# Expert-weight scaling over two attention slots, and routed rows turned ahead of the fourth query/key group

## The edit

The scaling of the expert weights (`scale_pair`, on ScalarE in the middle slot) becomes two functions: the bias part and the second weight matrix are scaled in the first slot, the first weight matrix at the start of the last slot's weight work. In the middle slot the turn of the routed rows goes ahead of the fourth query/key group (`qk`, 4), and the gate goes ahead of the sixth (or, in a first slot, group 0) in the queue. ScalarE drains group 3 ahead of the square, and group 4 behind the copy of the turned tail. VectorE's row statistics go between the two parts of the turned rows. Two of the indirect sends of a quad move from the middle to the last slot.

```diff
             # fill_order
-                if nxt:
-                    order += [(st, "x", 2)] if i == 0 else [(st, "qk", 4)] if i == 1 else [(st, "v", 1)]
+                if nxt and i != 1:
+                    order += [(st, "x", 2)] if i == 0 else [(st, "v", 1)]
...
                     order += [("rows", quad_at(st, TURN), m) for m in range(2)]
+                if nxt and i == 1:
+                    order += [(st, "qk", 4)]
+                if quad_at(st, GATE) is not None:
+                    order += [("gate", quad_at(st, GATE))]
                 if nxt and i < 2:
                     order += [(st, "qk", 5 * i)]
-                if quad_at(st, GATE) is not None:
-                    order += [("gate", quad_at(st, GATE))]
...
-            room = 5 if st == NT else len(queue) if st > NT else (1, 6, 5)[st % 3]
+            room = 5 if st == NT else len(queue) if st > NT else (1, 4, 7)[st % 3]
...
             # ScalarE
-            def scale_pair(loaded, r):
+            def scale_bias(loaded, r):
...
                 act.activation(st[:, :, 768:1152], st[:, :, 768:1152], ACT.Copy, scale=WS)
+
+            def scale_w1(r):
+
+                st = stage_in[r]
                 for h in range(2):
                     act.activation(st[:, :, 384 * h:384 * h + 384], ...
...
                     quant_qk(q + 1, 2, fill(st, "qk", 2))
-                if i == 1 and st <= 19:
-                    scale_pair(q * 80 + 80 * (3 - (st // 3 + 1) % 2), (st // 3 + 1) % 2)
+                if nxt and i == 1:
+                    quant_qk(q + 1, 3, fill(st, "qk", 3))
                 if i == 2 and st <= 20:
+                    scale_w1((st // 3 + 1) % 2)
                     high_bias(q + 1, q * 2 + 2, (st // 3 + 1) % 2)
                 if i == 0 and 3 <= st < NT:
                     high_w1(q * 2, st // 3 % 2)
+                if i == 0 and st <= 18:
+                    scale_bias(q * 80 + 80 * (3 - (st // 3 + 1) % 2), (st // 3 + 1) % 2)
...             # the square S_sq<-S_rho
-                if nxt and i == 1:
-                    quant_qk(q + 1, 3, fill(st, "qk", 3))
...             # the copies pTs<-pP
-                if nxt and i == 1:
-                    quant_qk(q + 1, 4, fill(st, "qk", 4))
...
                     last_rows(quad_at(st, TURN))
+                if nxt and i == 1:
+                    quant_qk(q + 1, 4, fill(st, "qk", 4))
...
             # VectorE
-                if quad_at(st, TURN) is not None:
-                    evac_rT(quad_at(st, TURN), 1)
                 if 3 <= st < NT + 3:
                     dve.wait_ge(s["resid"], n - 2)
                     dve.bn_stats(stb[:, m, :], xsel[:, m, :]).then_inc(s["stats2"], 1)
+                if quad_at(st, TURN) is not None:
+                    evac_rT(quad_at(st, TURN), 1)
...
             # TensorE
-                if nxt and i == 1:
-                    project_qk(q + 1, 4, fill(st, "qk", 4))
...
                         turn_rows(quad_at(st, TURN), m)
+                if nxt and i == 1:
+                    project_qk(q + 1, 4, fill(st, "qk", 4))
...
+                if quad_at(st, GATE) is not None:
+                    gate_rows(quad_at(st, GATE))
                 if nxt and i < 2:
                     project_qk(q + 1, 5 * i, fill(st, "qk", 5 * i))
-                if quad_at(st, GATE) is not None:
-                    gate_rows(quad_at(st, GATE))
```

More of the change, by code:

```diff
@@ L755, in _ @@
                     act.wait_ge(s["consts"], 1)
-                    scale_pair(160, 0)
+                    scale_bias(160, 0)
+                    scale_w1(0)
                 if q == 2:
```

## What the kernel has to compute

```python
h = tok(x)                                  # (32, 88, 192), the 88 tokens with the highest score
h = h + attn(layernorm(h))
h = h + ffn(layernorm(h))

def attn(x):                                # fq = round, clip and rescale to 8 bits
    q, k, v = split(fq(x @ Wqkv.T + b))
    a = log_int_softmax(fq(q @ k.T / 4))    # powers of two, 4 bits
    return fq(fq(a @ v) @ Wproj.T + b)

def ffn(x):
    t = rmsnorm(x) * scale
    vals, idx = top_k(t @ gate_w.T + gate_b, 4)
    y = swiglu(t @ w1[e] + b1[e]) @ w2[e] + b2[e]   # for each expert e
    return x + sum of the four experts' y, weighted by softmax(vals)
```

## Where the time went without the edit

| | before |
|---|---|
| median of 3 runs | 790.51 us (790.07 to 792.04) |
| the profiled execution: time, span | 788.26 us, 786.5 us |
| busy: VectorE (DVE) | 624.7 us, 79% |
| busy: ScalarE (ACT) | 546.8 us, 70% |
| busy: GpSimd (POOL) | 437.5 us, 56% |
| busy: TensorE (PE) | 408.7 us, 52% |
| a first slot, 234.10 to 249.80: DVE, ACT busy | 15.39, 12.75 of 15.70 us |
| the middle slot after it, 249.80 to 272.40: DVE, ACT busy | 14.20, 18.45 of 22.60 us |

### One profiled run, no edit

The page is one execution under the profiler, slowest core; times in us unless marked ns, Lnnn a source line. Parts: engine busy times, 40 slices in busy tenths (PEclk is TensorE's granted clock), DMA queues, the critical chain, the costliest instruction groups (busy, mean ns, idle before and its releaser), DMA issues. The chain is left out here.

```text
span 786.5 us, 16017 instructions
## 1 busy us (share of the span) xinstructions
PE 408.7 (52%) x4141; PEld 279.9 (36%) x4142; DVE 624.7 (79%) x1844; ACT 546.8 (70%) x914; POOL 437.5 (56%) x542
## 2 busy tenths in 40 slices
PE   0377545553434444544534332322999999999400
PEld 0123213232222232322312222211777777878300
DVE  3686478989599598796995988775998888888378
ACT  0235289998878788778788876426998899889300
POOL 9543263735417558378287386774366566666600
PEclk9999655555555555555555555555999999999655
DMA  8479999688201102002000001123344443333095
GB/s 185 52 166 321 319 318 296 200 264 258 60 1 39 58 24 72 25 24 85 11 24 30 29 5 49 64 79 90 94 126 122 118 121 111 108 114 98 3 380 209
DMA packets 102400, 93.47 MB, mean 119 GB/s; under 512 B 14822, under 2 KB 96493, under 8 KB 102338
## 3 DMA queue, kind: packets, MB, share of 16 engines
q1 hardware_dynamic: 88938, 72.87, 33.5%
q0 software_dynamic: 10272, 17.70, 6.5%
q10 hardware_dynamic: 3128, 2.16, 0.9%
HBM read 35.21 MB, written 61.24 MB: 123 GB/s over the span
## 5 line engine op out<-in xcount | busy, mean ns | idle before, releaser
L686 POOL DMA_INDIRECT expert_rows<-stage,dest x118 | 116.3, 985 | 85.8 <-DVE dest L1414 64.8
L622 POOL DMA_INDIRECT region<-rows,slots x60 | 65.4, 1090 | 17.8 <-issue 14.0
L1486 PE MATMUL pX<-arena,WA 128*128 128x384 f16 x86 | 35.3, 514 | 66.2 <-ACT arena L771 63.5
L537 POOL TENSOR_TENSOR w1s<-stage,w1s 128x384 f16<-128x384 f32 (+8 forms) x72 | 56.4, 784 | 9.6 <-ACT w1s L744 4.6
L1593 PE MATMUL pP<-idb,S_p 128*88 128x128 bf16 x192 | 25.8, 315 | 65.5 <-DVE S_p L1253 65.5
L1705 PE MATMUL pX<-w2s,stage 128*128 x472 | 56.8, 251 | 4.3 <-ACT stage L908 2.6
L651 POOL CAST oq<-o 128x384 bf16<-128x384 int8 x24 | 19.3, 804 | 68.7 <-ACT o L837 68.5
L1593 PEld LDWEIGHTS pP<-idb,S_p 128*88 128x88 bf16 x192 | 21.9, 191 | 70.8 <-DVE S_p L1253 68.8
L610 POOL CAST arena<-arena 128x384 bf16<-128x384 int8 x42 | 25.5, 614 | 38.1 <-ACT arena L771 37.8
L914 ACT ACTIVATE stage<-arena 128x512 f16<-128x512 f32 x59 | 37.2, 630 | 13.4 <-DVE arena L1410 12.2
L827 ACT ACTIVATE S_g<-S_w,kf 128x1056 int16<-128x1056 uint16 x24 | 30.3, 1264 | 21.6 <-DVE S_w L1227 21.6
(11 more groups left out here) (369 smaller groups left out, 1733.0 us busy)
## 6 DMA issues: line engine op xcount, KB each, us to landing
region<-zrow SPq DMA_DIRECT2D x45, 800.0 KB
arena<-region SPq DMA_DIRECT2D x59, 200.0 KB
w1s<-expert_rows SPq DMA_DIRECT2D x16, 384.0 KB, 8.0
stage<-in_L_ffn_w_dram SPq DMA_DIRECT2D x24, 192.0 KB
stage<-in_L_ffn_w_dram SPq DMA_DIRECT2D x8, 384.0 KB
w2s<-expert_rows SPq DMA_DIRECT2D x8, 384.0 KB, 13.8
arena<-in_x_dram SPq DMA_DIRECT2D x4, 672.0 KB
expert_rows<-stage,dest POOLq DMA_INDIRECT x118
```

Source lines behind the costliest of these rows:

```text
L537: pool.tensor_tensor(ws[rows, min(kind + 1, 3), two, to:to + width], st[rows, :, at:at + width], ws[rows, kind, two, to:to + width], ALU.s ...
L622: pool.indirect_dma_start(region_rows, bass.IndirectOffsetOnAxis(ap=slots[q % 3][:, i, m:m + 1], axis=0), rows[q % 3][:, i, :].bitcast(I16 ...
L686: pool.indirect_dma_start(y_dram, bass.IndirectOffsetOnAxis(ap=dest[(st - 7) % 8][:, j:j + 1], axis=0), ysb[b][:, j, :], None, bounds_chec ...
L1486: ins = pe.matmul(bank[:, 0:384], W[:, 128 * c:128 * c + 128], xT[:, kind, :], start=kind == 0, stop=kind == 2)
```

## On the chip

New time over old: 0.9602, so faster.

The changed kernel takes 759.26 us (median of 4 runs, 758.3 to 761.05) against 790.77 us before in the same session, a ratio of 0.9602 with a 95% interval of 0.9578 to 0.9627: 31.5 us less. The forecast was 768 us.

What follows compares the result with a forecast made beforehand. The prediction took the time to go where VectorE stands idle in middle slots, waiting for turned rows. 790.5 us less 27 gained plus 5 given back makes 768.5, stated as 768 us, range 759 to 778.

Steps and rivals of the forecast that it cites:

- what is given back: First and last slots: moved scalings cost about 1 us per quad, 5 us in five quads.
- The path: Middle slot: turned rows come 6.13 us late, behind the fourth group's drain, which follows ScalarE's scalings, square and copies.
- the walk: Middle slot, queues after the change: square near 256.9 us, rows near 258.5, exponential part at 260.2 rather than 265.6.
- The gain: Middle slots that turn routed rows: 5 to 6 us saved in each of five, 27 us.
- the prediction's 0.3 us: First and last slots: each moved part of the scalings costs some 0.3 us beyond the waits it fills.
- The two earliest quads: Quads that turn no rows and have less slack in the first slot: counted as zero.
- the smaller slack: First slot of the two earliest quads: less slack than in the other quads, counted as zero.
- The way to a slower kernel: ScalarE is the real limit: first and last slots pushed 3.9 us, middle gains about 3; 797 us; slower: chance 0.02.

## Review

### Why the prediction was right about the middle slots and wrong about what is given back

The main cause of the 31.5 us is that VectorE, which does the softmax and paces the attention part, waits far less in the five middle slots (7, 10, 13, 16 and 19) in which routed rows are turned while the next quad is projected. Its longest wait there, 5.71 to 6.13 us for the turned rows, fell to 0.20 to 2.60 us, and its 1.2 us wait for the gate went. These five slots lost 25.3 us of the 31.8 that slots 7 to 19 lost in the profiled execution. Three moves were tried one by one. Splitting the scalings alone brought 13.4 us. Changing the orders alone brought 18.1 us. In the kernel with both (and the indirect sends shared out as before), putting the fourth query/key group back ahead of the turn cost 11.0 us, and putting the gate back behind the sixth group cost 9.0 us. What the earlier drain of the third group and the later row statistics bring by themselves was not tried.

*The path.* The prediction said that the rows come late because the fourth group's drain stands ahead of them on TensorE, behind ScalarE's scalings, square and copies. That was right, and both halves of it are needed: with the scalings alone taken out, VectorE still waited 3.47 us for the rows; with the orders alone changed, the rows came in time but VectorE then waited 2.25 us for the square behind the scalings. In the slot that it was read from, the times of the walk held: rows 8.7 us into the slot, measured 8.4; exponential 10.4, measured 10.1. (The scalings are six operations and not five; their 3.85 us is right.)

*The gain, 5 to 6 us in each of five slots, 27 us.* Measured 6.46 and 6.41 us in the first two and 4.16 us in the other three, 25.3 us. The forecast let the turn wait only for the third drain and the transposes of the probabilities; it also waits for GpSimd. In the last three slots GpSimd has the low halves of the rows ready only 9.9 us into the slot, because seven sends held its weight work back, and TensorE waits 1.88 us for them. With two of the seven sends put back to the middle slot these slots fell from 18.47 to 16.05 us, which shows it. The forecast had no term for the moved sends.

*What is given back, 5 us.* This step failed: in the sum nothing was given back, and the first and last slots among slots 7 to 19 lost 6.5 us more. The prediction took ScalarE's slack as nearly used up and charged 1 us per quad. But in these slots VectorE does not wait for ScalarE at all (it is busy 14.3 us of 14.6 in a first one), and ScalarE's added 2.44 us in a last and 1.72 us in a first slot fitted into ScalarE's own waits. What changed is how long VectorE's operations take beside GpSimd's. In the last slot the later ScalarE puts GpSimd's low halves behind VectorE's small operations: with the split alone, and nothing else changed, the last slots went from 15.49 to 14.80 us, and the one small copy below accounts for that, 0.89 to 0.16 us. VectorE and GpSimd of the kernel before, and then the same two with the split alone:

```profile
337.32 0.89 DVE L1181 COPY rows<-idt 128x12 f32<-128x12 f32 x1
```

```profile
337.28 0.91 POOL L314 TENSOR_TENSOR arena<-arena 128x384 f16<-128x384 f32 x1
```

```profile
330.83 0.16 DVE L1187 COPY rows<-idt 128x12 f32<-128x12 f32 x1
```

```profile
331.40 1.25 POOL L313 TENSOR_TENSOR arena<-arena 128x192 f16<-128x192 f32 x1 [2.10 <-ACT arena L770]
```

In the first slot the split alone did cost something: the late first slots (12, 15 and 18) grew from 15.88 to 16.39 us, close to the prediction's 0.3 us but by another way. VectorE did not wait for ScalarE; its power (`S_pow`) took 1.61 us instead of 1.14, and `S_rho`, VectorE's input to the square, 1.55 instead of 1.30, beside GpSimd work that had shifted. The whole change also issues seven of a quad's sends in the last slot and not five; they keep GpSimd's weight work away from VectorE's power, which takes 0.42 us, and the slots fall to 14.60 us. But the same two sends cost the middle slot about what they save here: with them put back the changed kernel again takes 759.26 us, and with only them moved in the kernel before it takes 792.69 us against 791.87.

*The two earliest quads, counted as zero.* All slots ahead of the first turn together lost 0.84 us, but this zero is a balance. The middle slots 1 and 4 lost 2.3 and 2.1 us with the scalings gone, while slots 0, 2 and 3 grew by 0.7, 1.2 and 2.3. In these three the smaller slack that the prediction named, but priced at zero, ran out: the moved scalings stand ahead of the square, and VectorE's wait for the square rose from 0.34 to 1.71 us in slot 0, from nothing to 0.75 us in slot 2 and from nothing to 1.55 us in slot 3. Slot 3 of the changed kernel, VectorE:

```profile
147.07 1.32 DVE L1310 SCALAR_TENSOR_TENSOR S_e<-S_sq,kf,S_pow 128x1056 f32<-128x1056 f32 x1 [1.55 <-ACT S_sq L861]
```

*The way to a slower kernel, ScalarE as the real limit, 797 us.* It does not hold for the whole: with the scalings in the first and last slots and nothing else changed the kernel was 13.4 us faster, and its last slots were shorter, not longer. Only the three early slots just named behaved so.

The size that was off most is thus one term: plus 5 us forecast for the first and last slots against minus 6.5 measured, 11.5 us, of which the middle slots' shortfall of 1.7 us takes back a part. The time came out 8.7 us below the forecast 768 us, only 0.3 us inside the low end of the range, 759 us.

### What to carry to other kernels

In a pipeline where every engine runs in program order and several uses share one buffer in a fixed order, put first what the pacing engine waits for, and look at which use ahead of it must be drained by a busy engine; then expect the next operation of the chain to become the wait, as the square did here when only the orders were changed. Work moved onto an engine that is not the pacing one was free here as long as it fitted into that engine's waits, and was not to be charged by how full that engine was; look for the slots with fewer waits, as the first slot of the second quad here, where the pacing engine then waited 1.55 us. Check also what moves against what: a shift of one engine's work changes which of its operations run beside those of another. In the first and last slots that was worth 6.5 us, a fifth of the gain.

### What the runs showed of the hardware

Several VectorE operations took longer when GpSimd did arithmetic at the same time. `S_pow<-S_g` (128x1056, int16) took 0.42 us with GpSimd idle, 0.73 us beside GpSimd's casts, mostly 1.14 us in the midst of its subtractions (0.65 or 0.78 us in a few slots), and 1.61 us where it began in the tail of a cast and subtractions followed. Not all were touched: the reduction `negmx<-S_u` took 1.24 or 1.25 us in every slot of all eight kernels, whatever GpSimd did. In the first slot of before, beside subtractions:

```profile
348.30 1.14 DVE L1267 TENSOR_SCALAR S_pow<-S_g 128x1056 int16<-128x1056 int16 x1
```

```profile
347.88 4.82 POOL L537 TENSOR_TENSOR w1s<-stage,w1s 128x384 f16<-128x384 f32 x6 [0.94 <-ACT w1s L744]
```

And in the same slot of after, while GpSimd issues an indirect DMA:

```profile
327.83 0.42 DVE L1275 TENSOR_SCALAR S_pow<-S_g 128x1056 int16<-128x1056 int16 x1
```

```profile
327.42 1.34 POOL L624 DMA_INDIRECT region<-rows,slots  x1 [0.30 <-issue]
```

That an issue costs VectorE nothing does not hold for every operation. `S_p`, 0.43 us alone, took 0.61 us beside one in the same slot of before. VectorE, then GpSimd:

```profile
345.71 0.61 DVE L1253 TENSOR_SCALAR S_p<-S_rb 128x1056 int16<-128x1056 int16 x1
```

```profile
344.60 1.47 POOL L622 DMA_INDIRECT region<-rows,slots  x1 [0.30 <-issue]
```

GpSimd pays as well: its cast of `oq` in the first slot, 0.52 us in the changed kernel, took 1.42 us with the sends put back. There it began 0.50 us into VectorE's `S_rho` and ended 0.36 us after it. `S_rho` itself, though it began first, took 1.56 us there and 1.30 us in the changed kernel; why stays open. The 0.89 us of the small copy above ended 0.02 us after GpSimd's subtraction did, where 0.16 us is its time alone. The Trainium skill, page "SBUF — State Buffer", section "Who interferes with whom", says that VectorE's second pair of ports is GpSimd's only one, and that against a VectorE instruction in a two-port mode the one that issues first holds the pair for its whole length while the other is blocked. The copy agrees with that rule, and the cast, most of whose 1.42 us lies inside `S_rho`, agrees roughly; which ports and modes the operations used is not seen in a trace.
